# Spare rows by place for the empty tiles of a mixture-of-experts layer, with three changes of order around it

**Profiler page.** The page is one execution under the profiler, slowest core; times in us unless marked ns, Lnnn a source line. Parts: engine busy times, 40 slices in busy tenths (PEclk is TensorE's granted clock), DMA queues, the critical chain, the costliest instruction groups (busy, mean ns, idle before and its releaser), DMA issues.

```text
span 1623.0 us, 32794 instructions
## 1 busy us (share of the span) xinstructions
PE 1564.2 (96%) x9689; PEld 1356.9 (84%) x9690; DVE 1158.2 (71%) x2413; ACT 752.6 (46%) x2001; POOL 514.7 (32%) x656
## 2 busy tenths in 40 slices
PE   8999999999999999999999999999996999999993
PEld 5889898898989898898989898988974888888882
DVE  7867777776877777776877777777763866666663
ACT  4645353535535353535535453535442544444441
POOL 2212112121212111221212111221203677777773
PEclk9999999999999999999999999999997999999997
DMA  9111111011111111011111011010305766666664
GB/s 326 34 49 55 39 39 52 32 45 40 38 45 58 34 44 52 32 45 39 39 45 58 32 45 52 32 45 19 111 27 165 192 117 110 113 108 109 103 112 69
DMA packets 71467, 113.74 MB, mean 70 GB/s; under 512 B 8336, under 2 KB 34192, under 8 KB 71440
## 3 DMA queue, kind: packets, MB, share of 16 engines
q0 software_dynamic: 18928, 39.66, 14.0%
q1 hardware_dynamic: 52512, 73.75, 13.5%
HBM read 76.89 MB, written 36.50 MB: 70 GB/s over the span
## 4 chain that ended last, share of the span: by engine, by line
PE 79%; DMA 6%; issue 4%; DVE 3%; POOL 3%; POOLq 3%; ACT 2%; DVEq 0%; SPq 0%; ACTq 0%
PE bank L633 21%; PE bank L634 21%; PE bank L635 21%; DMA rows_out<-ysb,ids 4%; PE bank L767 4%; PE bank L811 2%; PE bank L698 1%; PE bank L697 1%; PE bank L686 1%; PE bank L976 1%; POOLq L1915 1%; PE bank L802 1%; PE bank L677 1%; POOL idg L1916 1%; PE bank L676 1%
## 5 line engine op out<-in xcount | busy, mean ns | idle before, releaser
L1046 ACT ACTIVATE tT_hi<-bank 128x512 fp32r<-128x512 f32 x256 | 152.3, 595 | 228.1 <-PE bank L767 167.1
L1062 ACT ACTIVATE probs<-probs,negmax 128x128 f32<-128x128 f32 x512 | 199.0, 391 | 96.2 <-DVE negmax L1327 94.6
L1859 POOL TENSOR_TENSOR rotc<-rotc,rots 128x256 f32<-128x256 f32 x64 | 47.1, 736 | 577.6 <-DVE rots L1372 577.6
L1287 DVE TENSOR_TENSOR tT_lo<-bank,tT_hi 128x512 fp32r<-128x512 f32 x256 | 173.7, 685 | 48.9 <-ACT tT_hi L1046 46.5
L633 PE MATMUL bank<-Bo_hi,tT_hi 128*128 128x512 f32 x512 | 204.8, 400 | 0.2 <-DVE tT_lo L1287 0.2
L634 PE MATMUL bank<-Bo_lo,tT_hi 128*128 128x512 f32 x512 | 202.3, 395 | 0.0
L635 PE MATMUL bank<-Bo_hi,tT_lo 128*128 128x512 f32 x512 | 201.9, 394 | 0.0
L634 PE MATMUL bank<-kvT_lo,q_abs 128*128 128x128 f32 x512 | 141.4, 276 | 0.0
L635 PE MATMUL bank<-kvT_hi,q_abs 128*128 128x128 f32 x512 | 140.6, 275 | 0.0
L1953 POOL DMA_INDIRECT rows_out<-ysb,ids x72 | 119.3, 1656 | 65.5 <-issue 29.8
L1871 POOL DMA_INDIRECT lists<-entry,slot x64 | 63.5, 992 | 219.8 <-DVE tokid L1518 190.9
(11 more groups left out here) (247 smaller groups left out, 4506.8 us busy)
## 6 DMA issues: line engine op xcount, KB each, us to landing
xn<-x_t SPq DMA_DIRECT2D x16, 512.0 KB, 3.5
xin<-x SPq DMA_DIRECT2D x16, 512.0 KB, 4.3
x<-x SPq DMA_DIRECT2D x32, 256.0 KB, 2.7
rows_out<-x SPq DMA_DIRECT2D x32, 256.0 KB, 2.0
xn_rows<-xn SPq DMA_DIRECT2D x32, 256.0 KB, 2.0
wi<-L_ffn_wi SPq DMA_DIRECT2D x16, 512.0 KB, 4.6
xn<-ctx SPq DMA_DIRECT2D x15, 512.0 KB, 3.5
up_r<-W_up SPq DMA_DIRECT2D x4, 1024.0 KB, 13.5
```

The costliest lines, as they stand in the source:

```text
L1046: act.activation(dst, o[:, n0:n1], ACT.Copy).then_inc(hi_done, 1)
L1062: ins = act.activation(probs[:, h, :], probs[:, h, :], ACT.Exp, bias=negmax[:, h:h + 1], accum_out=rowsum[:, h:h + 1])
L1287: ins = dve.tensor_tensor(dst, o[p0:p1, n0:n1], hi_part.bitcast(F32), ALU.subtract)
L1859: pool.tensor_tensor(c_[:, :, 0:h], c_[:, :, 0:h], s_[:, :, h:R], ALU.subtract).then_inc(rot_done, 1)
```

**Timings so far.**

| what | before |
|---|---|
| time, median of 3 | 1623.59 us |
| profiled execution: time, span | 1624.73 us, 1623.0 us |
| mean granted TensorE clock | 0.987 |
| PE busy | 1564.2 us (96%) |
| DVE busy | 1158.2 us (71%) |
| GpSimd busy | 514.7 us (32%) |
| PE busy in 1190 to 1250 us (attention hands over to the experts) | 47.58 of 60.00 us |
| PE busy in 1590 to 1610 us | 6.87 of 20.00 us |
| PE busy in 1610 to 1623 us | 0 |
| DMA in 10 to 20 us | 389 GB/s |

**Computes.**

```python
x = x + xattn(layernorm(x), ctx, itok)            # H=16 heads, HD=128, R=64, lookback 8
xf = layernorm(x).reshape(-1, 512)
logits = xf @ w_gate                               # E = 8
top_logits, top_idx = top_k(logits, 2)
weights = softmax(top_logits)
sorted_x = xf[argsort(top_idx.reshape(-1)) // 2]   # 8192 rows, sorted by expert
h0, h1 = ragged_dot(sorted_x, wi_0), ragged_dot(sorted_x, wi_1)     # 512 -> 256
y = ragged_dot(silu(h0) * h1, wo)                                   # 256 -> 512
x = x + sum over the token's two experts of weight * y
```

**Patch.** Four things. The spare rows grow from 128 to 384: the padding of the lists keeps the first 128, empty tiles with an even number name the second 128 and those with an odd number the third (`PADCOL + p % 2`), and an empty tile no longer asks for all adds of the other side. The zeros that fill the spare rows of `rows_out` and `xn2_rows`, three times as many, are stored behind GpSimd's first four rotary steps instead of ahead of them. In the last group DVE does its part of the second expert's split behind `pt12` and `normalise(g, 1, 3)`, not ahead of them. The first tile's `up` product is issued ahead of the turn of the second tile's tokens.

```diff
-ROWS = T + P
+SPARE = 3 * P
+ROWS = T + SPARE
...
-    t[:, C_PAD] = T + p
+    t[:, C_PAD:C_PAD + 3] = T + p[:, None] + np.array([0, P, 2 * P])
+    t[:, C_EMPTY] = PADCOL + p % 2
...
-        listed = sb("listed", [P, PADCOL + 1, 2], I32)
+        listed = sb("listed", [P, PADCOL + 2, 2], I32)
...
-            def up(i, wait_weights):
+            def up(i, wait_weights, between=None):
...
                     ins.then_inc(h_full[s], 1)
+                    if s == 0 and between:
+                        between()
...
-                up(i, wait_weights)
+                up(i, wait_weights, (lambda: turn_tokens(1, 1, 0)) if first else None)
...
             turn_tokens(0, 1, 0)
             idle_products(5, 2)
-            turn_tokens(1, 1, 0)
...
                 quarters(hs, u, r, "pv10")
+                quarters(hs, u, r, "pt12")
+                if more:
+                    latents_low(hs, u, r)
+                normalise(g, 1, 3)
                 if not more:
                     split(1)
-                quarters(hs, u, r, "pt12")
-                if more:
-                    latents_low(hs, u, r)
-                normalise(g, 1, 3)
...
-            chain(dve.tensor_tensor(t_new[:, :], t_new[:, :], t_end[:, :], ALU.max))
             dve.scalar_tensor_tensor(out=t_map[:, 1:2], in0=t_new[:, :], scalar=16.0,
                                      in1=cst[:, C_LANDED:C_LANDED + 1], op0=ALU.mult, op1=ALU.add)
...
-            dve.tensor_scalar(t_map[:, 2:3], t_map[:, 2:3], float(PADCOL), None, ALU.min)
+            dve.tensor_scalar(t_map[:, 2:3], t_map[:, 2:3], cst[:, C_EMPTY:C_EMPTY + 1], None, ALU.min)
...
             def spare_rows():
                 pool.wait_ge(spare_ready, 1)
+                half = SPARE // 4
                 for s in range(2):
-                    rows = slice(64 * s, 64 * s + 64)
-                    pool.dma_start(out[T + 64 * s:T + 64 * s + 64, :], zrow[rows, :])
+                    first = T + 2 * half * s
+                    pool.dma_start(out[first:first + 2 * half, :].rearrange("(p k) d -> p k d", k=2),
+                                   zrow[0:half, :].unsqueeze(1).to_broadcast([half, 2, D]))
-                pool.dma_start(xn2_rows[T:ROWS, :], zrow[:, :])
+                pool.dma_start(xn2_rows[T:ROWS, :].rearrange("(p k) d -> p k d", k=3),
+                               zrow[:, :].unsqueeze(1).to_broadcast([P, 3, D]))
...
-            spare_rows()
             for s in range(GB):
                 for half in range(2):
                     rotary(U_PRO, 0, 0, s, half)
+
+            spare_rows()
...
-            pool.tensor_copy(listed[:, PADCOL, :], prefill[:, 0, :])
+            pool.memset(listed[:, PADCOL:PADCOL + 2, 1], 0)
+            pool.tensor_copy(listed[:, PADCOL:PADCOL + 2, 0], cst[:, C_PAD + 1:C_PAD + 3])
```

More of the change, by code:

```diff
@@ L59 @@
 PADCOL = E * SLOTS
-C_ID, C_COS, C_SIN, C_KPOS, C_TOK, C_IOTA8, C_PAD, C_TILE, C_LANDED, C_END = (int(n) for n in np.cumsum(
-    [0, P, R, R, L + LOOKBACK, 4, 8, 1, 1, 1]))
+C_ID, C_COS, C_SIN, C_KPOS, C_TOK, C_IOTA8, C_PAD, C_TILE, C_LANDED, C_EMPTY, C_END = (int(n) for n in np.cumsum(
+    [0, P, R, R, L + LOOKBACK, 4, 8, 3, 1, 1, 1]))
 assert AHEAD <= P
@@ L1587, in group @@
                 quarters(hs, u, r, "pv10")
-                if not more:
-                    split(1)
                 quarters(hs, u, r, "pt12")
@@ L1593, in group @@
                 normalise(g, 1, 3)
+                if not more:
+                    split(1)
                 if more:
@@ L1744, in _ @@
                                            in1=t_map[:, 2:3], op0=ALU.mult, op1=ALU.max))
-            dve.tensor_scalar(t_map[:, 2:3], t_map[:, 2:3], float(PADCOL), None, ALU.min).then_inc(map_made, 1)
+            dve.tensor_scalar(t_map[:, 2:3], t_map[:, 2:3], cst[:, C_EMPTY:C_EMPTY + 1], None, ALU.min).then_inc(map_made, 1)
             dve.wait_ge(map_turned, 1)
@@ L1778, in scaled @@
             def scaled(n, k):
-                cols = [dve.value_load(col_of[0:1, bass.ds(n * 2 + (s - 2), 1)], min_val=0, max_val=PADCOL)
+                cols = [dve.value_load(col_of[0:1, bass.ds(n * 2 + (s - 2), 1)], min_val=0, max_val=PADCOL + 1)
                         for s in range(2)]
@@ L1825, in spare_rows @@
                 pool.wait_ge(spare_ready, 1)
+                half = SPARE // 4
                 for s in range(2):
-                    rows = slice(64 * s, 64 * s + 64)
-                    pool.dma_start(out[T + 64 * s:T + 64 * s + 64, :], zrow[rows, :]).then_inc(y_added[s], 16)
-                pool.dma_start(xn2_rows[T:ROWS, :], zrow[:, :]).then_inc(spare_st, 16)
+                    first = T + 2 * half * s
+                    pool.dma_start(out[first:first + 2 * half, :].rearrange("(p k) d -> p k d", k=2),
+                                   zrow[0:half, :].unsqueeze(1).to_broadcast([half, 2, D])).then_inc(y_added[s], 16)
+                pool.dma_start(xn2_rows[T:ROWS, :].rearrange("(p k) d -> p k d", k=3),
+                               zrow[:, :].unsqueeze(1).to_broadcast([P, 3, D])).then_inc(spare_st, 16)
             def spare_entries():
@@ L1899, in _ @@
             group(U_LAST, 0, G - 1, False)
-            pool.tensor_copy(listed[:, PADCOL, :], prefill[:, 0, :]).then_inc(spare_ready, 1)
+            pool.memset(listed[:, PADCOL:PADCOL + 2, 1], 0).then_inc(spare_ready, 1)
+            pool.tensor_copy(listed[:, PADCOL:PADCOL + 2, 0], cst[:, C_PAD + 1:C_PAD + 3]).then_inc(spare_ready, 1)
             pool.wait_ge(list_in, 16)
-            pool.wait_ge(spare_ready, 4)
+            pool.wait_ge(spare_ready, 5)
             pool.wait_ge(map_ready, 1)
@@ L1914, in pick @@
                 wait(pool, xt_full[s], turned)
-                col = pool.value_load(col_of[0:1, bass.ds(t, 1)], min_val=0, max_val=PADCOL)
+                col = pool.value_load(col_of[0:1, bass.ds(t, 1)], min_val=0, max_val=PADCOL + 1)
                 pool.tensor_copy(idg[s][k][:, :], listed[:, bass.ds(col, 1), 0]).then_inc(idg_ready, 1)
@@ L1940, in rows_of @@
                     wait(pool, y_added[s], n * 16 - 16)
-                    col = pool.value_load(col_of[0:1, bass.ds(n * 2 + (s - 2), 1)], min_val=0, max_val=PADCOL)
+                    col = pool.value_load(col_of[0:1, bass.ds(n * 2 + (s - 2), 1)], min_val=0, max_val=PADCOL + 1)
                     pool.tensor_copy(ids[s][k][:, :], listed[:, bass.ds(col, 1), 0]).then_inc(ids_ready[s], 1)
```

**Estimate beforehand.** PE was taken to bound the kernel nearly everywhere, but a chain of adds the last 25 us. End, split and zeros summed as 1623.6 - 11.6 - 0.5 - 0.3 = 1611.2 us, range 1608.5 to 1614.5.

**Outcome.** Run time went down by 0.93%.

| what | after |
|---|---|
| time, median of 3 | 1608.99 us (1607.19 to 1610.02) |
| ratio to before | 0.9907 (95% interval 0.9887 to 0.9926) |
| profiled execution: time, span | 1607.19 us, 1605.4 us |
| mean granted TensorE clock | 0.994 |
| PE busy | 1559.6 us (97%) |

The kernel is 14.6 us faster by the medians, 0.9%. The profiled execution is the fastest of the three, and that of the kernel before lies 1.1 us above its median; so the profiled pair differs by 17.6 us of span, 3 us more than the medians.

The account below looks back on a forecast made before the run.

Parts of the forecast that it names:

- The size of the end: Last four adds: empty tiles overlap, issues at about 1594, 1597, 1600.5 and 1603, the last instead of 1614.64; removes 11.6 us.
- a landing of 5.5 us: Last four adds: each waits only for its values and its own side's last add, landing some 5.5 us after issue.
- The split: VectorE, last group: pt12's low part starts up to 1.6 us earlier, 2.29 us of split delay later ones; 0.5 us gained.
- The first tile's product: First two tiles: product earlier, second's turn later, both end ahead of the fourth expert's split, which holds the next step; nothing.
- The zeros: Spare rows' zeros: the move takes 0.5 MB out of a full DMA stretch and puts 1.5 MB behind it; 0.3 us gained.
- The way to a slower kernel: Tiles not empty, end gains nothing; gap between first products keeps PE at half clock some 2 us longer; 1626 us; slower: 0.02.

**Why the prediction was near in total, and wrong in the handover.**

Forecast were 1611.2 us, with 1608.5 as the lowest of the range. Measured are 1608.99 us by the median, and 1608.5 by the ratio of 0.9907. Eight kernels were traced for this: the one before, the changed one, and six in which parts of the change are undone.

The main cause of the measured gain is the end of the empty tiles' wait, and it was predicted. The adds of four empty tiles at the end each waited for the add before to land, which put them 5.5 us and more apart. With that wait alone put back into the changed kernel, the distance from the last product to the last add went from 7.09 to 17.25 us and the time from 1608.99 to 1618.66 us.

The step that failed is what was counted for the other three parts of the change, above all at the handover from attention to the experts. The prediction had 0.5 us for the split, nothing for the order of the first products and 0.3 us for the zeros, 0.8 us in all. With only the wait put back, so with all three in place, the ratio to the kernel before was 0.9971 (0.9958 to 0.9983): they give 4.7 us together, 2.8 to 6.8 by the interval. Their single shares come from the traces. About 1.7 us of the gain in these, in the router's stretch, could be given to none of the parts.

- **The size of the end.** Predicted was 11.6 us, with the last add 5.4 us behind the last product by `wo`. Measured is 9.95 us, with 7.09 us; the six kernels without the wait lie between 6.44 and 7.14. The adds that run free were counted too early. The first went 2.1 us ahead of the product and not 3.6, because the add before it stood only 4.8 us ahead of the product, against 6.2 in the trace that the prediction counted from. It stood 4.7 to 5.2 us ahead in all seven other traces. In the one of the kernel before GpSimd's copies of the last gathers' row numbers took 1.31 us, in the changed kernel 2.85; why they differ stays open. Each of the other three adds kept that delay. The spacing of the adds was misread a little as well: what the prediction calls a landing of 5.5 us is 4.5 to 5.0 us to the landing (5.5 once) and 0.9 us more to the next issue.
- **The split.** Predicted was a gain of 0.5 us, since up to 1.6 us won for `pt12` would mostly be given back by the 2.29 us of the split in front of later low parts. That step failed. The low part of `pt12` went 3.3 us earlier against the one before it, and TensorE had work queued while the split ran: the 1.78 us that it had waited for the probabilities went, its busy time in 1194 to 1206 us rose from 9.62 to 11.40 us, and nothing was given back. Attention took 1153.7 to 1154.0 us in four traces with the old place of the split and 1152.0 to 1152.5 in four with the new, 1.7 us less in the mean.
- **The first tile's product.** Predicted was nothing for issuing it ahead of the second tile's turn, as both products end ahead of the fourth expert's split, which holds the next step. In the changed kernel the second product ends at 1247.9 us, inside that split (1247.0 to 1249.3), which still holds the inner values; but the step from there to "nothing" failed, as it left out the clock. In the kernel before TensorE stood still 2.51 us for the inner values in one piece, and the second pair then began at the lower of the clock's two levels, 1.2 GHz (a matmul took 0.63 us and not 0.39). With the second tile's turn and product later, the wait there is 0.77 us or less and the clock stays at 2.4 GHz. The first pairs took 67.1 to 67.6 us in the three kernels with that half clock, 64.9 us in one with the old order that escaped it, and 63.9 to 64.3 us in all four with the new one. By these traces the order gains about 3 us when the half clock would have come, and some 0.8 us when not. With the old order put back, two of four runs took 1611 us and two 1609; the median, 1610.22 us, is within the noise of 1608.99. In "TensorE: Matmul & The Clock Gate", Part 1, the Trainium skill tells of a gate that sets the clock by how busy the array has been lately, and whose switching varies from run to run. The traces agree: at this place half clock came behind waits of 1.26, 1.99 and 2.51 us and not behind 0.95 us or less, while a wait of 1.57 us a little earlier, in the new order, cost no clock.
- **The zeros.** Predicted was a gain of 0.3 us. The start did gain 0.28 us in the profiled pair, but that is luck: attention begins at 60.3 to 61.0 us in the five traces with the zeros late, and at 60.60 us in the kernel before. The change makes the zeros three times as many, and among the first loads they delay x: 11.2 us to landing instead of 8.5 in the kernel with only the end changed, so that attention begins 3.4 us late. The move saves those 3.4 us. Against the kernel before the start is neutral; with the zeros early the changed kernel took 1613.06 us (ratio 0.9937), so the change would have given about 10 us. In "DMA: Bandwidth & Descriptors", Queues, rings and completion order, the Trainium skill says that each DMA engine takes packets in turn from the queues that have work for it. That x landed 2.7 us later beside three times the zeros, which go by another queue, agrees with it.
- **The router's stretch**, from the last normalised rows to the tile map, fell from 10.32 to 8.60 us in the profiled pair, at a granted clock of 0.67 and then 0.80. The prediction had no term for it, and no part of the change issues work there. It goes with the place of the zeros all the same: the three kernels that store them early took 10.27 to 10.32 us at a clock of 0.67, the five that store them late 8.3 to 9.2 us at 0.79 to 0.81. That is one trace of each, and no link from the zeros, 1200 us earlier, to this stretch was found; so the cause stays open, and the stretch is counted for none of the parts.

Too large an end (by 1.6 us) and too small a rest (0.8 us against 4.7) partly cancelled. It is luck that the time still came out only 2.2 us below the forecast, at the low edge of the range. The way to a slower kernel that was named, full tiles at the end and a longer half clock at the handover, did not come about: the last four adds went without the other side's wait, so the tiles are empty; and the new gap between the two first products (1.57 us) cost no clock in any of the four traces that have it.

What stays open: the shares of the split and of the order are taken from stretches of single traces. Eight kernels agree in them, but in the medians neither stands clear of the noise alone, as runs of one kernel differ by up to 5.4 us; only the three parts together do. Whether the wait could have gone without the new rows was not run.

**What to carry to other kernels.**

A wait that guards a shared dummy destination can be a real chain at the end of a kernel. Removing it is worth what the chain took less what still holds each writer: four adds 5.5 to 6.4 us apart came to stand about 3 us apart, as each still waits for its values and for the add two before it, and 10 us were gained. When own rows make a filler transfer larger, look at what lands beside it: among the first loads the larger one cost 3.4 us. And when the order of two products is changed, ask where TensorE then stands still and what the clock does behind it: one wait of 1.26 to 2.51 us was followed by half clock in three of three traces, one of 0.95 us was not, and the same stretch cut up into shorter waits was not in four of four.

**What the runs showed of the hardware.**

The granted clock of one program differs from run to run. With the old order of the first products put back, two of four runs lay 2.3 us above the other two, at a mean clock of 0.990 to 0.991 against 0.993 to 0.994. An idle time of 1.26 us of TensorE ahead of the inner values' turn was followed by half clock, and one of 0.95 us at the same place was not. The length of the wait alone does not decide it, as one of 1.57 us a little earlier was followed by full clock in four of four traces.

Accumulating adds of 128 rows to DRAM took 5.4 us and more from issue to the next issue when each waited for the last, whether they went to the same 128 rows or to others (5.5 to 6.4 us in the kernel before, 5.4 to 5.5 with rows by place and the wait). The first three of the last four landed 4.6 to 5.5 us after their issue on shared rows and 4.5 to 4.6 on their own. But for the one landing of 5.5 us, the shared rows themselves cost no more than 0.2 us.

A load of 512 KB took 8.5 us to landing beside 0.5 MB of zeros of another queue, 11.2 and 11.6 us beside 1.5 MB, and 7.1 to 8.6 us in the five kernels that store the zeros later.
